# Making the decays of two steps in one of them, with two decay buffers, in a fused state-space and expert block

### Which function is being tuned?

```python
Adt = A[None, None, :] * dt
A_cumsum = jnp.cumsum(Ac, axis=-1)
L = jnp.exp(segment_sum(Ac))                      # the decays: -inf above the diagonal
Gm = jnp.einsum('bcihn,bcjhn->bhcij', C, B)
Y_diag = jnp.einsum('bhcij,bcjhd->bcihd', Gm * L, xs)
...
y = (Y_diag + Y_off).reshape(b, l + pad, NH, HD) + D_res
y = y * jax.nn.silu(gate)
var = jnp.mean(yg * yg, axis=-1, keepdims=True)
y = (yg * jax.lax.rsqrt(var + EPS)).reshape(b, l, DIN) * norm_w
...                                               # output projection, layer norm, experts
```

### What does the change do?

The buffer for the decays is doubled. In an even step s TensorE writes ps_diff for step s + 1, and after the gate product once more for step s + 2; ScalarE makes both decays there, the second one after xs_hi. In an odd step there is neither. In even steps ScalarE makes yt_hi ahead of the gate's silu, in odd steps behind it as before. The rows for steps s + 1 and s + 2 are both loaded in the even step.

```diff
--- before.py
+++ after.py
@@ -129,7 +129,7 @@
         hg_turn = sb("hg_turn", [P, 2, SEQ])
         rows_rhs = sb("rows_rhs", [P, 2, HALF_HEADS * P], BF16)
         rows_lhs = sb("rows_lhs", [P, 2, P], BF16)
-        decay = sb("decay", [P, HALF_HEADS, P])
+        decay = sb("decay", [P, 2, HALF_HEADS, P])
         mix = sb("mix", [P, HALF_HEADS, P])
         mix_hi = sb("mix_hi", [P, HALF_HEADS, P], BF16)
         mix_lo = sb("mix_lo", [P, HALF_HEADS, P], BF16)
@@ -188,7 +188,7 @@
         routed = ps_diff[:, :, :].rearrange("p (c a) i -> p c (a i)", a=ROUTED // P)
         hg = mix[:, :, :].rearrange("p h i -> p (h i)")[:, 0:CHUNKS * LORA].rearrange("p (c n) -> p c n", c=CHUNKS)
         hg_t = hg_turn[0:LP, :, :].rearrange("p a (c t i) -> p (a c) t i", c=2, t=LT)
-        fin = decay[:, :, :].rearrange("p (c a) i -> p c (a i)", c=2)
+        fin = decay[:, 0, :, :].rearrange("p (c a) i -> p c (a i)", c=2)
 
 
         consts_in, consts_done = sem("consts_in"), sem("consts_done")
@@ -363,7 +363,7 @@
             for dst, src in ((ident[:, :], ident_in), (tri[:, :], tri_in), (ids[:, :], expert_ids),
                              (lora_b[:, :, :], w_lora_b), (bias[:, :], dt_bias),
                              (alog_b[:, :], a_log.to_broadcast([P, HEADS])),
-                             (decay[:, :, :].rearrange("p h i -> p (h i)"), rows_rhs_in),
+                             (decay[:, 0, :, :].rearrange("p h i -> p (h i)"), rows_rhs_in),
                              (mix[:, 0, :], rows_lhs_in)):
                 sp.dma_start(dst, src).then_inc(consts_in, 16)
 
@@ -450,8 +450,10 @@
 
                 def body(g, last):
                     for s in range(STEPS):
-                        if not is_last(last, s):
+                        if s % 2 == 0:
                             load_rows(b, g, s + 1)
+                            if not (last and s + 2 == STEPS):
+                                load_rows(b, g, s + 2)
                         for i, tile in enumerate(next_tiles(s, last)):
                             load_tile(b, tile, tile_no(b, g, s + 1, i, last), tile_slot(b, s + 1, i, last),
                                       group_of(tile, g + (s == STEPS - 1)))
@@ -624,9 +626,7 @@
                         pe.wait_ge(conv_done, first_no(b, 1) - b)
                     ring_wait_pro(b, ("bg", c))
                     bg_product(c, ring_pro(b, ("bg", c)) % RING)
-                def open_step(g, s):
-
-                    h, c = (s // CHUNKS) % 2, s % CHUNKS
+                def differ(g, s):
 
                     pe.wait_ge(rows_in[s % 2], g * (32 * STEPS // 2) + 32 * (b * GROUPS * STEPS // 2 + s // 2 + 1))
 
@@ -637,6 +637,9 @@
                                                 start=True, stop=True)
                     last.then_inc(diff_done, 1)
 
+                def open_step(g, s):
+
+                    h, c = (s // CHUNKS) % 2, s % CHUNKS
                     pe.wait_ge(xs_done, done(b, g, s, 1))
                     for t in range(HT):
                         last = nc.tensor.transpose(ps_x[:, chunk(t)], x_cm[:, h, t, chunk(c)], ident[:, :])
@@ -667,6 +670,7 @@
                 pe.wait_ge(cum_split, b + 1)
                 if b == 0:
                     pe.wait_ge(masks_in, 16 * 4)
+                differ(0, 0)
                 open_step(0, 0)
                 for i in range(HALF_0_TILES, len(FIRST_TILES)):
                     first_tile(i)
@@ -702,6 +706,8 @@
                             if s == STEPS - 1:
 
                                 pe.wait_ge(conv_done, tile_no(b, g, STEPS - 3, 1, False) - b)
+                            if s % 2 == 0:
+                                differ(g, s + 1)
                             open_step(g, s + 1)
 
                             if s == CHUNKS - 1:
@@ -711,6 +717,8 @@
                             key = ("gate", s)
                             ring_wait(b, g, key, last_group)
                             gate_product((c + 1) % CHUNKS, ring_slot(b, key, last_group))
+                            if s % 2 == 0 and not (last_group and s + 2 == STEPS):
+                                differ(g, s + 2)
                         if s >= CHUNKS and not last_group:
 
                             if s == CHUNKS:
@@ -929,12 +937,18 @@
                     r = ring_pro(b, ("bg", c))
                     keep_bg(c, r, r % RING)
 
+                def turn_hi(g, s):
+
+                    act.wait_ge(y_turned, done(b, g, s))
+                    nc.scalar.activation(yt_hi[:, :, :].rearrange("p t i -> p (t i)"), ps_x[:, :],
+                                         ACT.Copy).then_inc(yt_hi_done, 1)
+
                 def make_decay(g, s):
 
 
                     act.wait_ge(diff_done, done(b, g, s))
-                    act.wait_ge(mix_done, done(b, g, s, 1))
-                    nc.scalar.activation(decay[:, :, :], ps_diff[:, :, :], ACT.Exp).then_inc(decay_done, 1)
+                    act.wait_ge(mix_done, done(b, g, s, 2))
+                    nc.scalar.activation(decay[:, s % 2, :, :], ps_diff[:, :, :], ACT.Exp).then_inc(decay_done, 1)
 
                 def hi_xs(g, s):
 
@@ -991,19 +1005,22 @@
                             act.wait_ge(ring_full, ring_no(b, g, ("gate", 0), last) if s == 0 else
                                         ring_no(b, g, ("out", s - 1), last) + 1)
                             hi_wout(half_no(b, g, h), 0)
-                        if not is_last(last, s):
+                        if s % 2 == 0:
                             make_decay(g, s + 1)
                         if c == 0:
                             hi_wout(half_no(b, g, h), 1)
                         if not is_last(last, s):
                             hi_xs(g, s + 1)
-
-
+                            if s % 2 == 0 and not (last and s + 2 == STEPS):
+                                make_decay(g, s + 2)
+                        if s % 2 == 0:
+                            turn_hi(g, s)
+                        if not is_last(last, s):
                             silu_gate(ring_no(b, g, ("gate", s), last), ring_slot(b, ("gate", s), last), (s + 1) % 2)
 
-                        act.wait_ge(y_turned, done(b, g, s))
-                        nc.scalar.activation(yt_hi[:, :, :].rearrange("p t i -> p (t i)"), ps_x[:, :],
-                                             ACT.Copy).then_inc(yt_hi_done, 1)
+
+                        if s % 2:
+                            turn_hi(g, s)
 
                         act.wait_ge(y_done, done(b, g, s))
                         act.wait_ge(sq_done, done(b, g, s, 1))
@@ -1283,7 +1300,7 @@
             close_input(0)
             dve.wait_ge(consts_in, 16 * 8)
             for slot in range(2):
-                nc.vector.tensor_copy(rows_rhs[:, slot, :], decay[:, :, :].rearrange("p h i -> p (h i)"))
+                nc.vector.tensor_copy(rows_rhs[:, slot, :], decay[:, 0, :, :].rearrange("p h i -> p (h i)"))
                 nc.vector.tensor_copy(rows_lhs[:, slot, :], mix[:, 0, :])
             nc.vector.tensor_copy(mix_lo[:, 0, 0:1], ident[:, 0:1])
             nc.vector.tensor_tensor(mix_lo[:, 0, 1:P], ident[:, 1:P], ident[:, 0:P - 1], ALU.add)
@@ -1351,7 +1368,7 @@
 
                     c = s % CHUNKS
                     dve.wait_ge(decay_done, done(b, g, s))
-                    nc.vector.scalar_tensor_tensor(out=mix[:, :, :], in0=decay[:, :, :], scalar=1.0,
+                    nc.vector.scalar_tensor_tensor(out=mix[:, :, :], in0=decay[:, s % 2, :, :], scalar=1.0,
                                                    in1=gram[:, c:c + 1, :].to_broadcast([P, HALF_HEADS, P]),
                                                    op0=ALU.min, op1=ALU.mult).then_inc(mix_done, 1)
```

### What did one profiled run look like?

The page is one execution under the profiler, slowest core; times in us unless marked ns, Lnnn a source line. Parts: engine busy times, 40 slices in busy tenths (PEclk is TensorE's granted clock), DMA queues, the critical chain, the costliest instruction groups (busy, mean ns, idle before and its releaser), DMA issues.

```text
span 1928.1 us, 33104 instructions
## 1 busy us (share of the span) xinstructions
PE 1780.1 (92%) x10664; PEld 1363.7 (71%) x10792; DVE 1447.4 (75%) x1945; ACT 1513.2 (78%) x2278; POOL 1134.4 (59%) x840
## 2 busy tenths in 40 slices
PE   5799999999999999998678999999999999999876
PEld 3677777777777777776556777777777777777654
DVE  5678778787778777876677787877778777877665
ACT  3888888888888888887258888888888888888851
POOL 3366666566666667565334666666656676666551
PEclk9899999999999999999789999999999999999997
DMA  3112121222212111111221211211111111211110
GB/s 137 60 51 73 67 72 39 77 66 73 67 44 82 63 66 65 51 50 46 94 79 53 79 63 49 73 71 66 53 64 67 72 67 45 93 50 66 45 55 23
DMA packets 48827, 124.15 MB, mean 64 GB/s; under 512 B 15136, under 2 KB 15648, under 8 KB 40336
## 3 DMA queue, kind: packets, MB, share of 16 engines
q1 hardware_dynamic: 48784, 123.60, 19.0%
HBM read 120.39 MB, written 2.88 MB: 64 GB/s over the span
## 4 chain that ended last, share of the span: by engine, by line
ACT 34%; DVE 27%; issue 22%; PE 9%; DMA 3%; POOL 2%; DVEq 1%; ACTq 1%; SPq 1%; POOLq 0%
DVE conv L1227 14%; ACT L832 5%; ACT L937 4%; ACT mix_hi L947 4%; ACT decay L937 4%; ACT wg_hi L803 3%; DVE mix L1354 3%; ACT y_sq L1010 2%; DMA load_raw<-w_out 2%; ACT yt_hi L1005 2%; ACT xs_hi L943 2%; PE ring L504 2%; PE ring L506 2%; PE ring L505 2%; ACT conv L822 2%
## 5 line engine op out<-in xcount | busy, mean ns | idle before, releaser
L1227 DVE SCALAR_TENSOR_TENSOR conv<-ring,par,conv 128x511 f32<-128x511 f32 (+2 forms) x480 | 355.9, 746 | 54.0 <-ACT conv L822 42.5
L1132 POOL TENSOR_TENSOR y<-y_sum,gate 128x512 f32<-128x512 f32 x128 | 167.8, 1311 | 305.1 <-DVE y_sum L1384 281.5
L1072 POOL TENSOR_TENSOR tile_lo<-tile_raw,tile_hi 128x512 fp32r<-128x512 f32 x162 | 235.2, 1461 | 178.0 <-ACT tile_hi L795 178.0
L1354 DVE SCALAR_TENSOR_TENSOR mix<-decay,gram 128x1024 f32<-128x1024 f32 x128 | 232.1, 1813 | 77.2 <-ACT decay L937 75.9
L504 PE MATMUL ring<-xn_hi,tile_hi 128*128 128x512 f32 x648 | 274.3, 423 | 14.8 <-POOL tile_lo L1072 10.9
L1360 DVE TENSOR_TENSOR mix_lo<-mix,mix_hi 128x1024 bf16<-128x1024 f32 x128 | 197.5, 1543 | 85.7 <-ACT mix_hi L947 85.5
L506 PE MATMUL ring<-xn_hi,tile_lo 128*128 128x512 f32 x648 | 255.9, 395 | 0.0
L505 PE MATMUL ring<-xn_lo,tile_hi 128*128 128x512 f32 x648 | 254.8, 393 | 0.0
L504 PE MATMUL ring<-wo_hi,yt_hi 128*128 128x512 f32 x512 | 215.1, 420 | 26.1 <-DVE yt_lo L1412 26.0
L504 PE MATMUL ring<-wg_hi,xn_hi 128*128 128x512 f32 x536 | 221.5, 413 | 5.4 <-POOL wg_lo L1080 3.6
L828 ACT ACTIVATE x_cm<-conv 128x512 f32<-128x512 f32 x128 | 80.8, 631 | 174.2 <-DVE conv L1227 172.8
(11 more groups left out here) (180 smaller groups left out, 4509.6 us busy)
## 6 DMA issues: line engine op xcount, KB each, us to landing
tile_raw<-w_xbc SPq DMA_DIRECT2D x160, 256.0 KB, 2.6
load_raw<-w_gate SPq DMA_DIRECT2D x32, 1024.0 KB, 4.9
load_raw<-w_out SPq DMA_DIRECT2D x32, 1024.0 KB, 4.9
part<-x_in SPq DMA_DIRECT2D x2, 1024.0 KB, 5.9
rows_rhs<-cum_rows SPq DMA_DIRECT2D x128, 6.0 KB
rows_lhs<-cum_rows SPq DMA_DIRECT2D x128, 6.0 KB
load_raw<-w_base SPq DMA_DIRECT2D x2, 1024.0 KB, 4.8
x_cm<-x_in SPq DMA_DIRECT2D x2, 1024.0 KB, 5.3
```

The source lines that it names most:

```text
L1072: nc.gpsimd.tensor_tensor(tile_lo[:, slot, :], tile_raw[:, slot, :], f(tile_hi[:, slot, :]), ALU.subtract).then_inc(tile_lo_done, 1)
L1132: nc.gpsimd.tensor_tensor(y[:, :], y_sum[:, :], gate[:, s % 2, :], ALU.mult).then_inc(y_done, 1)
L1227: ins = nc.vector.scalar_tensor_tensor(out=total[:, d:SEQ], in0=ring[:, bank, 0:SEQ - d], scalar=par[:, o + 3 - d:o + 4 - d], in1=total[:, ...
L1354: nc.vector.scalar_tensor_tensor(out=mix[:, :, :], in0=decay[:, :, :], scalar=1.0, in1=gram[:, c:c + 1, :].to_broadcast([P, HALF_HEADS, P] ...
```

### What were the times without the change?

| | before |
|---|---|
| timed runs, median of 3 | 1929.45 us (1928.52 to 1935.08) |
| the profiled execution: its own time, its span | 1930.24 us, 1928.1 us |
| TensorE matmuls busy | 1780.1 us (92% of the span) |
| ScalarE busy | 1513.2 us (78%) |
| VectorE busy | 1447.4 us (75%) |
| GpSimd busy | 1134.4 us (59%) |
| table load ahead of the decay (L937) | x128, 164.2 us, 1283 ns each |
| table load ahead of the gate (L832) | x128, 164.2 us, 1283 ns each |
| idle time of VectorE before mix (L1354), for the decay | 75.9 us |
| mean granted clock of TensorE | 0.978 of full speed |

### What was predicted before the run?

The prediction took TensorE to bound the kernel, with ScalarE's savings worth only the TensorE waits that ScalarE causes. From 1929.45 us it took 18 off and added 5 back, giving 1916 us, range 1900 to 1934.

### Faster or slower?

The edit cost 6.7% of the run time.

| | before | after |
|---|---|---|
| median | 1929.24 us (4 runs) | 2059.37 us (4 runs, 2057.34 to 2061.89) |
| ratio, 95% interval | | 1.067 (1.0657 to 1.0684): slower |
| span of the profiled execution | 1928.1 us | 2055.1 us (its own time 2057.34 us) |
| ScalarE busy | 1513.2 us | 1365.0 us |
| table loads, decay and gate | 128 and 128 | 66 and 66 |

The loads went as planned, and the time rose by 130 us. The page of the kernel after: busy time of each engine, the granted clock in 40 slices, and four of the costliest groups (x count, then busy us, mean ns of one, then the idle time just before them and its releaser).

What follows compares the result with a forecast made beforehand.

Steps and rivals of the forecast that it cites:

- TensorE sets the pace: From 200 to 400 us TensorE is busy 196.32 of 200 us; ScalarE's savings count only through TensorE waits that ScalarE causes.
- about 18 us of waits for yt_lo and tile_lo would go: In the grouped steps yt_hi comes sooner, removing about 18 us of TensorE's waits of 26.0 (yt_lo) and 10.9 us (tile_lo).
- 5 us would be given back: In even steps mix_lo gets tight and TensorE waits until the first decay is read from ps_diff: 5 us on both.
- The way to the slower side that was named: At mix_lo and ps_diff, 0.5 us in each of 64 even steps, 32 against 12 saved: 1949 us; slower chance 0.08.

### Why was the prediction wrong?

The forecast was 1916 us, and 2059.4 us were measured (1929.2 before). A group has eight steps, 0 to 7, and the changed kernel makes two decays in each even one. The main cause is that the second decay waits for the gate product and has the silu load behind it, which puts all of ScalarE's later work in that step back, by 2.4 us in step 2 and 1.9 us in step 6; there that work is the high part of the gate weights and the scaling of a convolution tile, and it reaches TensorE. With the pairing undone in steps 2 and 6 alone the kernel took 1969.0 us, so 90 of the 130 us hang on those pairs. The second cause is that VectorE's multiplication of the decays by the Gram block (mix) now starts ahead of GpSimd's subtraction that makes tile_lo, the low part of the next tile of weights, and keeps it waiting. With mix held back until tile_lo was done the kernel took 2013.9 us, 45.5 us less. Both edits together gave 1948.6 us. That is 110.7 us less, where the two by themselves would make 135.9, so they overlap.

- That TensorE sets the pace, and that ScalarE's saved time is worth only the waits it takes from TensorE: right. ScalarE's busy time fell by 148 us and the time rose.
- That about 18 us of waits for yt_lo and tile_lo would go: half right. The wait for yt_lo fell from 26.0 to 13.4 us. The wait for tile_lo rose from 10.9 to 60.8 us. The prediction took tile_lo for a thing that starts from ScalarE and so gains when ScalarE is early; but GpSimd runs it behind y, the sum times the gate, and VectorE, early with mix, lengthened it from 1.3 to 2.3 us.
- That 5 us would be given back, in mix_lo and in the wait before the second ps_diff: this is the step that failed. Those two waits did stay small beside the loss, though over twice the 5 us: 8.2 us for mix_lo, 1.5 us before, and 5.4 us for ps_diff, none before. But the prediction saw that in even steps ScalarE's later work moves by 1.5 to 2 us (2.4 and 1.9 were measured) and then followed only the gate, the square and mix_hi. It did not follow the two jobs behind them, the gate weights and the convolution tile, and so put their cost at nothing. The wait for the low part of the gate weights rose from 3.6 to 59.8 us. The scaling of the convolution tile moved from 10.1 to 12.5 us into step 2, which holds up VectorE, y and the next tile product. That there is such a second path was shown when two of the four pieces of the weights were made ahead of the load: that wait fell to 28.7 us, the one for tile_lo rose to 85.3, and the time was 2066.0 us.
- Unseen was what the old place of the load was worth. Before, the silu load ran while TensorE made the gate product and cost next to nothing there. With the exponential left out of the old kernel, so that no step had a load, the high part of the gate weights came only 0.4 us sooner in step 2; the kernel took 1973.6 us, slower and not faster, in part since the earlier decay let mix start ahead of tile_lo there too (the waits for tile_lo rose from 10.9 to 42.6 us). In the changed kernel with mix held back, leaving the loads out the same way brought that work 1.45 us sooner and gave 1961.5 us against 2013.9. There the load is on the path. The change took away loads that were nearly free and put a remaining one where it costs.
- Unseen too was the clock. TensorE waited about 2 us for the gate weights in steps 3 and 7. In the 3.4 us behind one such wait the granted clock was 0.65, with matmuls of 0.63 us instead of 0.39; it fell behind 14 of these 30 waits and stayed at 1.00 behind the other 16. TensorE's busy time rose from 1780 to 1815 us with the work the same. Part of that is only in the records, as the trace before lacks those of 128 of the 256 products into ps_diff; with all of these left out on both sides it rose from 1752 to 1778 us. So about 26 us of the 130 are slower matmuls, and the rest is time in which TensorE stands idle.
- The way to the slower side that was named, 0.5 us in each even step at the two new waits, has the right sign and a seventh of the size (20 us against 130). The wait before the second ps_diff is real: with both causes taken away as above, step 4 was still 1.4 us longer than before, 0.5 us of it for that wait and 0.4 for the products themselves, which TensorE makes there and not in step 5. That is about what the 15 us left over amount to.

The lock between mix and tile_lo is what the Trainium skill describes (SBUF — State Buffer, "Who interferes with whom"): a VectorE instruction with two inputs in SBUF and a GpSimd instruction that reads SBUF exclude each other, and whichever starts first keeps the port for the whole instruction. The traces agree to about 0.1 us. In step 2 before, tile_lo ends at 754.18 and mix, started at 753.07, ends 1.09 us after that; in step 2 after, mix ends at 805.09 and tile_lo, started at 803.97, ends 1.14 us after that. The shortest mix and the shortest tile_lo take 1.21 and 1.26 us. From the start of the first to the end of the second it is 2.39 us in one order and 2.48 us in the other; only one of the two is what TensorE waits for.

The Trainium skill also advises to batch activations by table set (ScalarE: Activation LUTs, "Table sets: the hidden batching unit"). By that rule alone this change gains; the measured times say that it depends on where the load stood. The load itself takes 1.28 us in every row here, as the Trainium skill states (ScalarE: Activation LUTs, "What ACT_TABLE_LOAD costs"). The further 1.38 us of drain that it counts for a switch do not show: in step 2 before, the load ends at 754.85 and the gate starts at 754.86.

### What carries over to other kernels?

Before a load or any other fixed cost is taken away, ask what its engine would be waiting for in that place: a cost under a wait can be nearly free, and what is put behind the wait instead is not. When one instruction is added to an engine that works in program order, follow every job behind it in that step to its consumer, not only the next two or three; the loss here was in the sixth and eighth. An operation that becomes ready earlier can start ahead of one on the critical path and take a port from it, so a producer made faster may need a wait that keeps the old order.

### What did the runs show of the hardware?

- VectorE (two SBUF inputs, 128x1024 f32) and GpSimd (128x512 f32) took turns, not shares: the one that started second took 2.2 to 2.3 us where the first took 1.3, in either order (step 2 before and after). A wait added on VectorE, and nothing else, made the kernel 45.5 us faster.
- Stops of TensorE of 1.94 to 2.24 us were followed by a lower granted clock in 14 of 30 cases and not in the other 16. In one of the 14 the mean over 3.4 us was 0.65, and the matmuls of 128x512 took up to 0.63 us instead of 0.39. With the stops cut to 0.94 to 1.04 us, two pieces of the gate weights being made earlier, the clock stayed at 1.00 behind all 29.
- Two table loads of 1.28 us in a step delayed the work behind them by 0.4 us where ScalarE would else have waited for a matmul group. With a second decay behind that group and mix held back, leaving the loads out brought the same work 1.45 us sooner.
